# Whole projections behind every second score part in a fused macaron block

### What is the reference?

```python
def _L0_attn_ref(x, Wq, Wkv, Wo):
    q = x @ Wq
    kv = x @ Wkv
    k, v = jnp.split(kv, 2, axis=-1)
    ...
    dots = jnp.einsum('bhid,bhjd->bhij', q * scale, k)
    dots = jnp.where(causal, dots, MASK_VAL)
    attn = jax.nn.softmax(dots, axis=-1)
    out = jnp.einsum('bhij,bhjd->bihd', attn, v).reshape(b, sl, d)
    return out @ Wo

x = x + 0.5 * _L0_ffn_ref(_layernorm(x, axis=-1), ...)
x = x + _L0_attn_ref(_layernorm(x, axis=-1), ...)
x = x + 0.5 * _L0_ffn_ref(_layernorm(x, axis=-1), ...)
```

### What does the change do?

Each projection was issued in two halves, behind two parts. Now both halves stand behind one part, and the part beside it holds no projection. ScalarE's reading of a query or key chunk follows the part with the last half, so for "ch" 0 to 2 it moves one part forward, and for "v" likewise. The output projection's first half and the last chunk's first half move back to the part of their second half; with that the order in the ring changes: the "rank" piece now comes ahead of the first "wo", and "nm" ahead of "ch" 3. No instruction is added or taken away.

```diff
--- before.py
+++ after.py
@@ -334,31 +334,26 @@
                     s[4] += [("xo", o, 0, None), ("xo", o, 1, None)]
             if p == 1 and live(q):
                 for j in range(4):
-                    s[j + 1].append(("ch", q, j // 2, j % 2))
+                    s[1 + j // 2 * 2].append(("ch", q, j // 2, j % 2))
             if p == 2 and live(o):
-                s[0].append(("wo", o, 0, 0))
-                s[4].append(("wo", o, 0, 1))
+                s[4] += [("wo", o, 0, 0), ("wo", o, 0, 1)]
             if p == 2 and live(o - 2):
                 s[1].append(("rank", o - 2, 0, None))
             if p == 3 and live(q):
-                s[1].append(("ch", q, 2, 0))
-                s[2].append(("ch", q, 2, 1))
+                s[1] += [("ch", q, 2, 0), ("ch", q, 2, 1)]
             if p == 3 and live(o):
-                s[3].append(("wo", o, 1, 0))
-                s[4].append(("wo", o, 1, 1))
-            if p == 4 and live(q):
-                s[0].append(("ch", q, 3, 0))
+                s[3] += [("wo", o, 1, 0), ("wo", o, 1, 1)]
             if p == 4 and live(i):
                 s[3].append(("nm", i, 0, None))
             if p == 4 and live(q):
-                s[4].append(("ch", q, 3, 1))
+                s[4] += [("ch", q, 3, 0), ("ch", q, 3, 1)]
             if p == 6 and live(o):
                 s[3] += [("xb", o, 0, None), ("xb", o, 1, None)]
             if p == 7 and live(o):
                 s[0].append(("gate", o, 0, None))
             if p == 7 and live(q):
                 for j in range(4):
-                    s[j + 1].append(("v", q, j // 2, j % 2))
+                    s[1 + j // 2 * 2].append(("v", q, j // 2, j % 2))
             return s
 
         USERS = [w[:3] for i in IT for p in range(NSTEP) for part in pieces(i, p) for w in part if w[3] != 1]
```

### Where does the old version spend its time?

The page is one execution under the profiler, slowest core; times in us unless marked ns, Lnnn a source line. Parts: engine busy times, 40 slices in busy tenths (PEclk is TensorE's granted clock), DMA queues, the critical chain, the costliest instruction groups (busy, mean ns, idle before and its releaser), DMA issues.

```text
span 2012.0 us, 44565 instructions
## 1 busy us (share of the span) xinstructions
PE 1623.8 (81%) x13288; PEld 1220.2 (61%) x13288; DVE 1300.5 (65%) x3477; ACT 1112.2 (55%) x2787; POOL 1146.2 (57%) x1798
## 2 busy tenths in 40 slices
PE   3354588899935989898999999999998729999994
PEld 3354587888833555555555555655554428888884
DVE  6755266777733766777677777777767336777774
ACT  2332255566622666666666666666665415666663
POOL 4766288877753434455444455444453335777776
PEclk9999999999967999999999999999999859999997
DMA  5231111111108766755656764756660120111110
GB/s 187 77 116 67 55 44 55 54 58 58 49 28 142 107 104 102 116 99 104 107 97 106 128 103 102 115 93 107 110 110 31 60 75 25 61 56 59 58 56 21
DMA packets 146497, 166.14 MB, mean 83 GB/s; under 512 B 16310, under 2 KB 136668, under 8 KB 146270
## 3 DMA queue, kind: packets, MB, share of 16 engines
q1 hardware_dynamic: 132046, 126.75, 32.9%
q0 software_dynamic: 13440, 35.72, 5.7%
q10 hardware_dynamic: 784, 0.81, 0.1%
HBM read 100.75 MB, written 63.25 MB: 82 GB/s over the span
## 4 chain that ended last, share of the span: by engine, by line
PE 55%; DVE 11%; issue 10%; POOL 9%; ACT 8%; DMA 4%; DVEq 2%; SPq 1%; POOLq 0%; ACTq 0%
PE bank L1367 18%; PE bank L1527 8%; PE bank L1511 6%; PE bank L1491 5%; PE bank L1555 4%; ACT space L904 4%; DVE bm L1266 3%; PE bank L1374 3%; PE bank L1359 2%; PE bank L1452 2%; PE bank L1493 2%; DVEq L402 1%; PE bank L1440 1%; POOL rs L710 1%; POOL sorted L595 1%
## 5 line engine op out<-in xcount | busy, mean ns | idle before, releaser
L1266 DVE TENSOR_REDUCE bm<-bank 128x4 f32<-128x512 f32 x640 | 435.3, 687 | 241.2 <-PE bank L1493 239.3
L904 ACT ACTIVATE space<-bank 128x512 f32<-128x512 f32 x640 | 369.8, 595 | 308.4 <-PE bank L1527 197.2
L746 POOL TENSOR_SCALAR_AFFINE_SELECT space<-space 128x256 f32<-128x256 f32 x512 | 199.7, 408 | 441.5 <-ACT space L904 440.7
L852 ACT ACTIVATE space<-bank 128x256 bf16<-128x256 f32 x560 | 207.2, 375 | 197.8 <-PE bank L1440 175.9
L1491 PE MATMUL bank<-ks,qsa 96*128 96x512 bf16 (+3 forms) x1024 | 277.2, 310 | 48.8 <-DVE bm L1266 30.5
L1511 PE MATMUL bank<-qsa,ks 99*128 99x512 bf16 (+3 forms) x1024 | 247.6, 303 | 57.6 <-ACT space L904 50.6
L1367 PE MATMUL bank<-w_h,xtO_l 128*128 x1120 | 252.2, 308 | 47.3 <-issue 25.9
L1367 PEld LDWEIGHTS bank<-w_h,xtO_l 128*128 128x128 f32 x1120 | 199.1, 196 | 61.7 <-issue 61.7
L1491 PEld LDWEIGHTS bank<-ks,qsa 96*128 96x128 bf16 x1024 | 100.7, 98 | 201.8 <-DVE bm L1266 120.5
L1226 DVE SCALAR_TENSOR_TENSOR space<-bank,rs,qsa 128x256 f32<-128x256 f32 x280 | 116.4, 477 | 156.5 <-issue 96.3
L1493 PE MATMUL bank<-mask_q,identb 128*128 128x128 bf16 x1024 | 195.8, 223 | 0.0
(11 more groups left out here) (252 smaller groups left out, 4422.0 us busy)
## 6 DMA issues: line engine op xcount, KB each, us to landing
scratch<-chunks SPq DMA_DIRECT2D x64, 384.0 KB, 2.5
qsa<-scratch SPq DMA_DIRECT2D x192, 128.0 KB, 4.7
ks<-scratch SPq DMA_DIRECT2D x192, 128.0 KB, 8.2
qsa<-sorted SPq DMA_DIRECT2D x140, 132.0 KB, 2.1
x<-out_dram SPq DMA_DIRECT2D x16, 512.0 KB, 5.4
res<-out_dram SPq DMA_DIRECT2D x16, 512.0 KB, 10.4
x<-in_L_attn_x_dram SPq DMA_DIRECT2D x6, 512.0 KB, 4.1
res<-in_L_attn_x_dram SPq DMA_DIRECT2D x5, 512.0 KB, 4.0
```

What stands on the lines that cost most here:

```text
L746: ins = eng.affine_select(out=v, in_=v, compare_op=ALU.is_ge, fill=0.0, base=0, pattern=[[0, 2], [1, P]], channel_multiplier=-1)
L852: ins = eng.activation(junk[:, (4 if done == "z" else 0) + 2 * b + m, :], halves(src(b))[:, m, :], ACT.Square, accum_out=dst[:, 2 * b + m: ...
L904: eng.activation(dst, v, ACT.Exp, scale=SCALE).then_inc(sem["exp_ready"], 1)
L1266: eng.tensor_reduce(dst, src, AX.X, ALU.max).then_inc(sem["block_maxima"], 1)
```

### How fast was the old version?

| what | value |
|---|---|
| median of 3 runs | 2019.47 us (2005.67 to 2021.35) |
| profiled execution, its own time | 2013.68 us |
| its span | 2012.0 us |
| TensorE busy over the span | 1623.8 us (81%) |
| VectorE / ScalarE / GpSimd busy | 65% / 55% / 57% |
| TensorE busy, 900 to 1,100 us | 183.06 of 200 us, granted clock 0.98 |
| VectorE busy, 900 to 1,100 us | 142.03 of 200 us |
| ScalarE busy, 900 to 1,100 us | 130.39 of 200 us |
| one maximum over a score bank (line 1266) | 687 ns mean, x640 |
| one exponential of a score bank (line 904) | 595 ns mean, x640 |

### What was expected?

TensorE was taken to bound the attention stage; a loss of 1.0 us an iteration, 16 us over 16, less a 10 us gain made 6 us slower: 2026 us, range 2003 to 2052 us.

### What happened to the run time?

Run time stayed within half a per cent, up by 0.49%.

The changed kernel takes 2022.59 us (median of 20 runs, 2017.15 to 2028.34), the kernel before 2013.39 us (20 runs, 2000.55 to 2021.35). The ratio is 1.0049, with a 95% interval from 1.0034 to 1.0064: about 9 us slower. The profiled execution took 2028.34 us with a span of 2026.6 us. The diff takes five lines out of the file, so line 1491 of before is line 1486 now, 1511 is 1506, 1266 is 1261 and 904 is 899.

What follows compares the result with a forecast made beforehand.

Steps and rivals of the forecast that it cites:

- TensorE bounds the stage, so only waits and order count: Attention stage: TensorE busy 183 of 200 us; with no instruction removed, only the order of pieces and scores can win or lose.
- The gain, 0.08 us for each merged pair, 10 us in all: Attention projections: each of 8 merged pairs saves 0.08 us at a first product, 0.6 us an iteration, 10 us over 16.
- ScalarE's two passes delay an exponential by 0.5 us: End of step 1, after chunk 1: part 4's exponential follows ScalarE's two passes, so TensorE newly waits 0.5 us.
- 0.3 us at step 4, for VectorE's maxima behind a second pair of bare parts: Step 4's start: VectorE begins with row maxima and half-projection filler on either side is gone, costing 0.3 us.
- 0.2 us at the values' end: End of the value projections: a loss of 0.2 us, counted within 1.0 us an iteration.
- The strong way to a slower end, waits that double to make 2070 us: Attention stage: late exponentials push masks and value products, doubling 57 us of waits; about 2070 us; slower by over 1%: 0.28.

### Why was the prediction right?

The forecast was 2026 us, within 1% and more likely slower than faster, and 2022.59 us came, 9.2 us above the kernel before by the medians (ratio 1.0049, 1.0034 to 1.0064). The net loss was put at 6 us, on a median of before (2019.47 us, 3 runs) that 20 runs brought down to 2013.39. In the attention stage each step has five score parts, TensorE's score matmuls for two readers with two banks each; behind some parts stands a projection of the next sequence, in halves before and whole after. The main cause is the one named in the forecast: two score parts without a projection (bare parts) stand next to each other where step 1 ends and step 2 begins, and TensorE waits there for both readers of the score banks, VectorE's maximum and ScalarE's exponential. Step 2 grew from 8.04 to 8.62 us, and with only chunk 1's second half put back between the two parts it took 8.03 us and the kernel 2011.92 us, level with the 2013.39 us of before. Point by point:

- **TensorE bounds the stage, so only waits and order count.** Right for the steps that the change touched: with no instruction more or less, an undisturbed iteration went from 59.05 to 59.43 us. It does not hold where TensorE pauses for VectorE, in steps 5 and 6: five extra matmuls put into those pauses left the iteration of the kernel before at 59.06 us.
- **The gain, 0.08 us for each merged pair, 10 us in all: the step that failed.** It was read from a first product that takes 0.20 us to the next start where the following ones take 0.12. Whole projections won nothing. Step 1, with two merged pairs, kept its 6.43 us, and step 7, with two more, went from 7.94 to 7.92. Step 3, with another two, took 6.09 us, and 6.10 in the kernel before with the new order of the ring but all halves kept. The longer spacing behind the first product is the tail of the score matmuls ahead of it, and whatever follows them pays for it: before, the second product of a chunk started 921.26 - 920.81 = 0.45 us behind the keys; after, the next score started 985.43 - 985.21 = 0.22 us behind the keys, and a further product inside a projection costs 0.23 us (981.39 - 981.16), 0.45 us together. A long spacing in front of an instruction was taken for a cost of switching to it.
- **ScalarE's two passes delay an exponential by 0.5 us.** Right in mechanism and near in size: 0.36 us. With a query or key chunk finished, ScalarE reads it twice before the next exponential. Moving those passes behind the exponential, with TensorE's order unchanged, cut step 2 from 8.62 to 8.26 us. The other 0.22 us is VectorE's maximum of the part ahead, which the forecast did not count in this place.
- **0.3 us at step 4, for VectorE's maxima behind a second pair of bare parts.** Right: 0.21 us measured (8.22 to 8.43 us), and 8.21 us with chunk 3's first half alone put back between the two parts.
- **0.2 us at the values' end.** Nothing came of it: behind the value projections of step 7 one bare part is followed by transposes of the next sequence, and neither step 7 nor the step behind it grew (7.94 to 7.92 and 8.55 to 8.54 us).
- **Not foreseen: a gain of 0.39 us in step 3.** The projections, transposes and router pieces take three banks in turn, and the new order of this ring gives chunk 2 a bank that is free early. In the kernel before, with that order and all halves kept, step 3 fell from 6.48 to 6.10 us.
- **The strong way to a slower end, waits that double to make 2070 us.** It did not come: the kernel took 2022.59 us, and in 800 us of the stage TensorE's recorded waits for ScalarE and VectorE, 39.6 and 17.0 us, became 38.0 and 18.2.

So a gain and a loss of about 10 and 16 us were forecast. Measured in iterations 2 to 14 are losses of 13 x 0.58 = 7.5 us in step 2 and 13 x 0.21 = 2.7 us in step 4, and a gain of 11 x 0.39 = 4.3 us in step 3, net 5.9 us. The sum came out near in part by luck: a gain that does not exist stood in for one that was not seen.

What is left of the 9.2 us, some 3 us, is settled only in part. In the two profiled executions, from the first score matmul to the start of the last score part, the changed kernel took 940.5 us against 926.9: 3.3 us more in iterations 0 and 1, 8.4 us in iterations 2 to 14, 1.9 us in the last. The first two run partly at half clock in both kernels, and in the middle nine stretches at half clock against six added a further 2 to 3 us to this pair. All runs together allow an estimate: within one kernel, a run whose mean granted clock was lower by 0.001 took about 1.3 us longer (one slope through the 130 runs whose clock is on record, each kernel with a level of its own). The changed kernel's 20 runs had a mean clock of 0.9537, 50 runs of the kernel before 0.9551. So about 2 us of the difference go with the clock and about 7 us remain at equal clock. Why the changed kernel has the lower clock is not shown: five extra matmuls in TensorE's pauses raised it in both kernels, to 0.9592 before and 0.9577 after, and left the two 9.9 us apart.

### What carries over to other kernels?

In this kernel, with two banks between the producer and each of its readers, one short slot between two long ones was free (steps 1 and 7 did not grow), and two in a row cost 0.21 and 0.58 us: spread filler so that it never leaves two slots empty, and look most carefully where a reader has other work of its own first. Merging pieces saved no switching time here; expect none unless the spacing on both sides of the seam, read from start to start, adds up to less than the two pieces apart. In a ring of banks a change of order also changes whose release each piece waits for, which won 0.39 us in step 3 here; list who stood three places ahead, before and after.

### What did the runs show of the hardware?

Extra work made the kernel before faster. Five matmuls of 512 columns in an iteration, put where TensorE waited for VectorE in steps 5 and 6, took it to 2008.19 us, ratio 0.997 (0.9948 to 0.9991), and the mean granted clock over the span rose from 0.9548 (19 runs of the kernel before beside it) to 0.9592 (10 runs). By the estimate above of 1.3 us for 0.001, that rise is worth 5.7 us, as much as the means of these runs fell (2013.5 to 2007.7 us). Two stretches of the changed kernel's timeline show what happens without them, TensorE alone: step 5 of one iteration, in which it is busy for 3.66 of 4.73 us, and the step 6 that follows (us, busy, granted clock, DMA).

```profile
1008.57:1013.30 4.73, 3.66 (x29) 1.00 0.54 129
1013.30:1023.35 10.05, 8.58 (x66) 0.83 0.45 91
```

The engine paused for VectorE at full clock, and behind that part of step 6 ran at half clock, 1.2 instead of 2.4 GHz: 10.05 us where an undisturbed step 6 takes 8.67. It does not happen in every iteration. The Trainium skill (TensorE: Matmul & The Clock Gate, A second HAM failure mode: psum-queue depth-cycling) tells of a kernel whose short pauses between groups of matmuls made the clock go back and forth; the trace agrees as far as that the stretches stand behind the step with the pauses in the two kernels without extra matmuls, and that filling two of the pauses left 4 of 6.
